# Blocks 0 and 1 of a graph attention layer: a running maximum over two halves of eight tiles

### What does this kernel compute?

```python
# x: (8, 2048, 512) f32, adj: (8, 2048, 2048) int32, symmetric, with a full diagonal
h = relu(layernorm(x))                              # eps 1e-5
s_src, s_dst = h @ w_src, h @ w_dst                 # one number for each node
scores = leaky_relu(s_src[:, :, None] + s_dst[:, None, :] + b, 0.2)
scores = where(adj + eye == 0, -inf, scores)
attn = softmax(scores, axis=-1)
out = x + attn @ h
```

### What does the change do?

For blocks 0 and 1 the softmax runs in two rounds. The maximum over tiles 0 to 7 gives a first gate, with which those eight tiles are scored, exponentiated and multiplied. The search goes on over tiles 8 to 15 and gives the final gate. Between the two halves, the partial sums that lie in PSUM are scaled in place by the exponential of the difference of the two gates: the four main banks by ScalarE, the rest with the row sums by VectorE. There are now six gate rounds where there were four. In block 0 the gate of tiles 0 to 3 and 8 to 11 is added by TensorE in a PSUM bank, that of the other eight by a DMA. TensorE makes six low parts of h where it made eight, two of them between units, and VectorE five pairs where it made four. The first unit is no longer taken in two halves of its columns, and the orders of all engines through blocks 0 and 1 are written out.

```diff
+    HEAD = T // 2
+    FLASHED = 2
+    ROUNDS = Q + FLASHED
-    ACT_OPENS_0 = [4, 5, 6]
-    DVE_OPENS_0 = [0, 1, 2, 3, 7]
-    H_HI_ACT = [0, 1, 2]
-    H_HI_CAST = [3, 4, 5, 6, 7]
+    ACT_OPENS_0 = [4, 5, 6, 7]
+    DVE_OPENS_0 = [0, 1, 2, 3]
+    H_HI_ACT = [0, 1]
+    H_HI_CAST = [2, 3, 4, 5, 6, 7]
-    PE_LO = [0, 1, 2, 3, 4, 5, 6, 7]
-    DVE_LO = [4, 5, 6, 7]
+    PE_LO = [0, 1, 2, 3, 4, 5]
+    DVE_LO = [3, 4, 5, 6, 7]
+    GATED_BY_PE = [0, 1, 2, 3, 8, 9, 10, 11]
+    GATED_BY_DMA = [1, 3]
-    SINGLES = 4
+    SINGLES = 2
...
             pool.wait_ge(consts_ready, CONSTS)
-            for n in range(4):
-                norm_scalars(n)
+            norm_scalars(0)
             load_adj(0, 0)
+            norm_scalars(1)
+            norm_scalars(2)
+            norm_scalars(3)
+            norm_scalars(4)
             load_adj(0, 1)
...
+            def set_fade(b):
+                act.wait_ge(gate_step_ready, b + 1)
+                nc.scalar.activation(fade[:, b, :], gate_step[:, b, :], ACT.Exp).then_inc(fade_ready, 1)
+
+            def fade_main(n):
+
+                b, w = n // W, n % W
+                if w < W - 1:
+                    act.wait_ge(head_main_done, (W - 1) * b + w + 1)
+                else:
+                    act.wait_ge(unit_done, T * b + HEAD)
+                act.wait_ge(fade_ready, b + 1)
+                product = acc[n % BANKS][:, 0:MAIN]
+                nc.scalar.activation(product, product, ACT.Copy, scale=fade[:, b, w:w + 1]).then_inc(main_faded, 1)
...
+            take_gate_row(0)
+            take_s_row(1)
+            high_half(0)
+            exponentials(0)
+            high_half(1)
+            exponentials(1)
+            exponentials(2)
+            exponentials(3)
+            open_pair(0, 4)
+            open_pair(0, 5)
+            low_part_of_h(4)
+            high_halves(1)
...
+            def fade_rest(b):
+                dve.wait_ge(head_rest_done, b + 1)
+                dve.wait_ge(fade_ready, b + 1)
+                rest = acc_rest[:, 0:rest_at(W)].rearrange("p (w c) -> p w c", w=W)
+                nc.vector.tensor_tensor(rest, rest, fade[:, b, :].rearrange("p (w c) -> p w c", c=1).broadcast_to([P, W, REST + 1]),
+                                        ALU.mult).then_inc(rest_faded, 1)
...
+            search(0, 3)
             sum_dot(11, 0)
+            fold(0)
             sum_dot(12, 0)
             sum_dot(13, 0)
+            gates(0)
             sum_dot(14, 0)
             sum_dot(15, 0)
+            score_unit(0)
+            set_d_steep(slice(HEAD, T))
+            score_unit(1)
+            make_masks(0, 2)
+            score_unit(2)
+            low_half(0)
+            score_unit(3)
+            low_half(1)
+            low_part_of_h(3)
+            low_part_of_h(4)
+            search(0, 4)
+            make_masks(0, 3)
+            search(0, 5)
+            low_halves(1)
...
+            def gate_tile(t):
+                wait_side_bank(pe, "gate", t)
+                bank = side_bank("gate", t)
+                r = gate_round(0, t)
+                pe.wait_ge(mask_ready, t // GROUP + 1)
+                pe.wait_ge(gate_ready, 2 * (r + 1))
+                nc.tensor.matmul(bank[:, 0:C], ident_h[:, 0, :], masks(0)[:, t, :], start=True, stop=False)
                 for w in range(W):
-                    last = nc.tensor.matmul(turn_ps[:, w, :], gate[:, w:w + 1].broadcast_to([P, P]), ident_h[:, 0, :],
+                    last = nc.tensor.matmul(bank[:, w * P:(w + 1) * P], gate[:, r, w:w + 1].broadcast_to([P, P]),
+                                            ident_h[:, 0, :], start=False, stop=w == W - 1)
+                last.then_inc(tile_gated, 1)
...
+            spread_gate(0)
+            gate_tile(0)
+            gate_tile(1)
             spread_s(1)
-            for u in range(Q * T):
+            gate_tile(2)
+            gate_tile(3)
+            multiply(0)
+            sum_h_lo(4)
+            multiply(1)
+            sum_h_lo(5)
+            multiply(2)
+            multiply(3)
+            turn_best(1)
+            multiply(4)
+            spread_gate(1)
+            gate_tile(8)
+            gate_tile(9)
+            multiply(5)
+            gate_tile(10)
+            gate_tile(11)
+            multiply(6)
+            turn_best(2)
+            multiply(7)
+            spread_gate(2)
+            multiply(8)
...
```

More of the change, by code:

```diff
@@ L69, in gnn_layer @@
[L69 to L77, removed]
-    SINGLES = 4
+    SEARCH_AT = {(3, k): 2 * K + at for k, at in enumerate((-2, -1, 1, 2, 3, 3, 4, 4))}
@@ L79, in gnn_layer @@
+    MASK_AT = {(3, g): 2 * K + at for g, at in enumerate((-3, -1, 1, 2))}
+    SUM_S_AT = {2: (K, K + 1, K + 1, K + 2), 3: (2 * K, 2 * K + 1, 2 * K + 2, 2 * K + 2)}
+    NORM_BATCHES = [(k,) for k in range(K)]
+    SINGLES = 2
     S_AT = {2: 3, 3: 3}
@@ L297, in wait_h_lo, with last_round, gate_round, block_of @@
                 eng.wait_ge(h_lo_by_dve, DVE_LO.index(t // 2) + 1)
-        def units(n):
-            return n + 1
+        def last_round(b):
+            return 2 * b + 1 if b < FLASHED else b + FLASHED
+        def gate_round(b, j):
+            return 2 * b if b < FLASHED and j < HEAD else last_round(b)
+        def block_of(r):
+            return r // 2 if r < 2 * FLASHED else r - FLASHED
+        def first_round_of(r):
+            return r < 2 * FLASHED and r % 2 == 0
+        def closed_by_dve(b, j):
+            return b > 0 and j < GROUP
+        def closed_through(b, j):
+            return GROUP * (b - 1) + j + 1
+        def tiles_gated(j):
+            return GATED_BY_PE.index(j) + 1
+        def side_number(kind, m):
+            return [use[0:2] for use in SIDE].index((kind, m))
+        def side_bank(kind, m):
+            return acc[SIDE[side_number(kind, m)][2]]
+        def wait_side_bank(eng, kind, m):
+            n = side_number(kind, m)
+            before = [use for use in SIDE[:n] if use[2] == SIDE[n][2]]
+            if not before:
+                if SIDE[n][2] < W:
+                    eng.wait_ge(turned_dots_ready, len(TURNED))
+                return
+            kind, m = before[-1][0:2]
+            if kind == "gate":
+                eng.wait_ge(score_ready, m + 1)
+            else:
+                eng.wait_ge(h_lo_by_act, m + 1)
         def rest_at(w):
             return w * (REST + 1)
+        def dots_ps(k):
+            return acc[2 + k % DOT_BANKS][:, 0:2]
         block = ctx.enter_context(nc.Block())
@@ L469, in first_exponentials, with take_gate_row @@
[L469 to L478, removed]
+            def take_gate_row(r):
+                act.wait_ge(gate_spread, 2 * (r + 1))
+                if r >= 2:
+                    b = block_of(r - 2)
+                    groups = [g for g in range(G) if gate_round(b, GROUP * g) == r - 2]
+                    if b > 0 and 0 in groups:
+                        act.wait_ge(gated_ready, closed_through(b, GROUP - 1))
+                    for g in groups:
+                        if g in (GATED_BY_DMA if b == 0 else range(1, G)):
+                            act.wait_ge(gate_added[b][g], 16)
+                row = turn_ps[:, :, :].rearrange("p w i -> p (w i)")
+                nc.scalar.activation(gate_row[:, r % 2, 0, :], row, ACT.Copy).then_inc(gate_row_ready, 2)
@@ new lines, in _ @@
+            take_dots(1)
+            take_turned(2)
+            take_turned(3)
+            normalise(6)
+            normalise(7)
+            take_dots(2)
+            take_turned(4)
+            normalise(8)
+            take_dots(3)
+            normalise(9)
+            take_turned(5)
+            take_dots(4)
+            normalise(10)
+            take_turned(6)
+            normalise(11)
+            take_s_row(0)
+            take_turned(7)
+            take_dots(5)
+            normalise(12)
@@ L530, in _ @@
             open_pair(0, 5)
+            low_part_of_h(4)
+            high_halves(1)
             open_pair(0, 6)
[L532 to L544, removed]
+            open_pair(0, 7)
@@ new lines, in _ @@
+            high_halves(5)
+            open_pair(1, 4)
+            fade_main(0)
+            fade_main(1)
+            fade_main(2)
+            fade_main(3)
+            take_gate_row(2)
+            open_pair(1, 5)
+            open_pair(1, 6)
+            exponentials(12)
+            exponentials(13)
+            open_pair(1, 7)
+            high_halves(6)
+            exponentials(14)
+            exponentials(15)
+            high_halves(7)
+            exponentials(16)
+            exponentials(17)
@@ L545, in _ @@
+            exponentials(31)
+            high_halves(15)
+            take_gate_row(4)
+            for q in range(2 * K - AHEAD, PAIRS):
                 b, k = q // K, q % K
@@ L767, in _ @@
             nc.vector.memset(filler, 0.0).then_inc(filler_ready, 1)
-            for k in range(K):
-                norm_stats(k)
+            norm_stats(0)
+            norm_stats(1)
+            norm_stats(2)
```

(177 more changed lines are left out.)

510 lines of the change are left out of this document (255 added, 255 removed).

### What does the profiler show before the change?

How to read it: one execution, slowest core, us unless ns; L and a number is a source line. 1 busy time by engine, 2 the same in 40 slices (tenths; PEclk the granted TensorE clock), 3 DMA queues, 4 the chain that set the end, 5 groups by cost and what they waited for, 6 DMA issues and landing times.

```text
span 217.8 us, 4643 instructions; the slowest of 8 cores (216.5 to 217.8 us)
## 1 busy us (share of the span) xinstructions
PE 209.6 (96%) x1778; PEld 117.7 (54%) x1778; DVE 167.9 (77%) x309; ACT 139.4 (64%) x211; POOL 38.4 (18%) x69
## 2 busy tenths in 40 slices
PE   6999998899999999999999999999999999999992
PEld 2478753355555555555555555555555555555551
DVE  0698799898999999999994989999537896532014
ACT  3299879688899559968983849796418374441000
POOL 2378950350000056000001600000024000000000
PEclk9999999999999999999999999999999999999999
DMA  5997999999995019999610891200209920000005
GB/s 125 294 308 130 153 177 218 199 165 194 201 155 106 0 27 177 127 199 185 161 32 20 132 225 56 74 0 3 52 0 156 227 99 6 0 3 0 0 3 193
DMA packets 14570, 24.95 MB, mean 115 GB/s; under 512 B 1099, under 2 KB 8019, under 8 KB 14548
## 3 DMA queue, kind: packets, MB, share of 16 engines
q0 software_dynamic: 9472, 15.47, 44.8%
q1 hardware_dynamic: 4928, 9.18, 13.4%
q10 hardware_dynamic: 148, 0.01, 0.0%
HBM read 21.76 MB, written 4.20 MB: 119 GB/s over the span
## 4 chain that ended last, share of the span: by engine, by line
PE 63%; DVE 11%; issue 6%; ACT 3%; DVEq 1%; ACTq 0%
PE acc L953 18%; PE acc L948 18%; PE acc L949 18%; DVE score L725 3%; PE acc_rest L968 2%; PE acc_rest L972 2%; PE acc_rest L970 2%; DVE best L625 2%; ACT prob L487 1%; DVE h_lo L591 1%; ACT prob_hi L502 1%; DVE prob_lo L733 1%; ACT open_d L429 1%; DVE mask L603 1%; DVEq L86 0%
## 5 line engine op out<-in xcount | busy, mean ns | idle before, releaser
L949 PE MATMUL acc<-h_lo,prob_hi 128*128 128x460 f16 x256 | 91.5, 357 | 0.0
L948 PE MATMUL acc<-h_hi,prob_hi 128*128 128x460 f16 x256 | 91.4, 357 | 0.0
L953 PE MATMUL acc<-h_hi,prob_lo 128*128 128x460 f16 x256 | 90.7, 358 | 0.0
L487 ACT ACTIVATE prob<-score,dots 128x512 f32<-128x512 f32 x63 | 42.8, 715 | 21.8 <-DVE score L725 21.6
L740 DVE SCALAR_TENSOR_TENSOR prob_lo<-prob,prob_hi 128x1024 f16<-128x1024 f32 x30 | 36.6, 1221 | 12.6 <-ACT prob_hi L502 12.6
L502 ACT ACTIVATE prob_hi<-prob 128x1024 f16<-128x1024 f32 x30 | 31.7, 1057 | 16.4 <-PE acc L953 14.2
L953 PEld LDWEIGHTS acc<-h_hi,prob_lo 128*128 128x128 f16 x256 | 24.5, 97 | 25.2 <-DVE prob_lo L733 0.5
L349 POOL DMA_DIRECT2D mask<-gate_row x11 | 14.3, 1791 | 117.0 <-ACT gate_row L467 105.5
L949 PEld LDWEIGHTS acc<-h_lo,prob_hi 128*128 128x128 f16 x256 | 24.7, 97 | 18.8
L948 PEld LDWEIGHTS acc<-h_hi,prob_hi 128*128 128x128 f16 x256 | 24.7, 96 | 18.8
L429 ACT ACTIVATE open_d<-mask,dots 128x512 f16<-128x512 f16 x48 | 30.8, 706 | 1.2 <-DVE mask L603 1.2
(11 more groups left out here) (95 smaller groups left out, 201.3 us busy)
## 6 DMA issues: line engine op xcount, KB each, us to landing
mask<-in_adj POOLq DMA_DIRECT2D x16, 512.0 KB, 18.2
mask<-gate_row POOLq DMA_DIRECT2D x11, 512.0 KB, 8.9
x_sb<-in_x SPq DMA_DIRECT2D x8, 512.0 KB, 9.7
out<-x_sb SPq DMA_DIRECT2D x16, 256.0 KB, 3.0
h_hi<-h_full POOLq DMA_DIRECT2D x5, 256.0 KB, 12.1
s_row<-s_rows SPq DMA_DIRECT2D x2, 256.0 KB, 3.3
w_src_b<-in_w_src SPq DMA_DIRECT2D x1, 256.0 KB, 6.2
s_rows<-s_turned SPq DMA_DIRECT2D x2, 2.0 KB
```

Source lines behind the costliest of these rows:

```text
L487: nc.scalar.activation(prob[:, q % 2, half, :], score[:, q % 2, half, :], ACT.Exp, bias=dots[:, j, 0:1]).then_inc(prob_ready, 1)
L948: nc.tensor.matmul(out_main, p_hi, hi[:, 0:MAIN], start=start, stop=False)
L949: nc.tensor.matmul(out_main, p_hi, lo[:, 0:MAIN], start=False, stop=False)
L953: return nc.tensor.matmul(acc[(FIRST[b] + w) % BANKS][:, 0:MAIN], p_lo, hi[:, 0:MAIN], start=False, stop=stop)
```

### What were the times without the change?

| | us |
|---|---|
| time before, median of 3 runs (220.28 to 220.96) | 220.35 |
| the profiled execution's own span, slowest core (all cores 216.5 to 217.8) | 217.8 |
| TensorE busy | 209.6 (96%) |
| VectorE busy | 167.9 (77%) |
| ScalarE busy | 139.4 (64%) |
| first matmul of the product stream (line 948) starts | 42.45 |
| TensorE busy in 210 to 217.8, from which the stream's end is read (about 213.9) | 3.92 |
| VectorE: one search pass (line 625) | 0.69 |
| VectorE: one making of four masks (line 603) | 0.69 |
| VectorE: opening a pair of tiles (line 612) | 0.62 |
| VectorE's wait for the first mask, up to 23.85 | 1.25 |
| ScalarE: one opening of a tile (line 429) | 0.71 |
| a DMA that adds the gate to four masks, issue to landing | 8.9 |

### Did it help?

Slower: a run takes 2.6% more time than it did.

The change makes the kernel slower: 226.3 us (225.97 to 227.82, 4 runs) against 220.66 us (220.28 to 221.22, 4 runs) for the kernel before on the same chip, ratio 1.0263, 95% interval 1.0222 to 1.0304. The profiled execution has a span of 224.2 us on its slowest core, where the kernel before had 217.8, so 6.4 more.

A forecast was written before the change was run, and what follows sets the result against it. The prediction took TensorE's stream of 64 product units as the bound, with VectorE nearly as full. From 220.35 us it took 5.5 for the earlier start, added 4.9 of stream work and 1.5 of gaps: 221.2 us, range 218.0 to 224.5.

The forecast's parts named there:

- The stream starts near 37 us, 5.5 earlier: Before the first score: less VectorE search, mask, opening and gate work was to start TensorE's product stream 5.5 us earlier.
- 4.9 us go into the stream: TensorE's stream: four gate tiles (1.7 us), two low-part sums of h (2.3), two more gate turns and spreads (0.9).
- Gaps of about 1.5 us more: After the stream's first two units: TensorE idle about 1.5 us more, as VectorE and ScalarE get added work.
- The fades hide behind the other row blocks' products: Rescaling of partial sums between the two halves was to hide behind other row blocks' products; no separate cost was given.
- The strongest way to the other side: Low-part sums fall into start-up gaps; stream starts 6.3 us earlier, pays 3.9: about 218 us. Faster by over 0.3%: chance 0.30.

### Why was the prediction right about the direction and wrong about the size?

The kernel took 226.3 us, 5.6 more than before. Predicted were 221.2 us, with a range of 218.0 to 224.5, and slower as the likelier side. The main cause is this. The change moves work from in front of the product stream (the 64 units' matmuls) into its first units on all three engines, and the stream got 4.98 us longer for it (171.11 to 176.09 us from its first to its last main matmul). The earlier start that should have paid for this did not come: on the slowest cores the stream starts at 43.69 us, where it started at 42.45, and on the median core at 41.6, where it started at 41.9. It is the start by which the forecast missed: it had 5.5 us of gain there and 6.4 us of cost in the stream. The direction came out, but not by that sum: its gain was missing, and its cost was too high by 1.4 us.

- **"The stream starts near 37 us, 5.5 earlier": this step failed.** The sum counted the VectorE work that is no longer ahead of the first score and took it off the start in full. VectorE instead stood idle for 3.49 us at the dot products of the first eight tiles and for 1.26 us at the maximum that TensorE turns for the first gate. Both were late because TensorE ran at 1.2 GHz from 19 to 36 us: the change leaves out the idle matmuls (matmuls whose result nobody reads) between the opening's turns and dot products, and the turns and dot products alone did not keep the clock up. With 29 idle matmuls put back and nothing else changed the granted clock was 1.00, the two waits were 1.99 and 0.17 us, the median core's stream started at 39.8 us in place of 41.6, and the kernel took 223.69 us (ratio to before 1.0153, where the change alone has 1.0263). This is the only part of the loss that one edit gave back, about 1.1% of the time.
- **The rest of the missing start.** Even at full clock the start came 2.8 us later than predicted. On its slowest core VectorE still waited 1.99 us for the last of these dot products, which it had at 30.14 us, and then had a list of 8.3 us to its first score at 38.44. TensorE was busy for all of 19 to 36 us in that run, with 23 of the added matmuls ahead of the last dot products, so part of the 1.99 us may be their own cost. With the opening's load order of before put back alone the start stayed (41.5 against 41.6 us), but there the clock was down, and VectorE's gain ended in a wait of 4.1 us for the dot products. How the wait, the list and the loads share the 2.8 us at full clock is open.
- **"4.9 us go into the stream": the size came out by luck, the reasoning did not hold.** The stream grew by 4.98 us. The single terms were near: a low-part sum of h took 1.07 us where 1.13 was forecast, and two gate tiles stand 0.88 us ahead of the next unit where 0.86 was. But the step said that the stream is as long as TensorE's own list. With the two low-part sums cut short it stayed at 176.09 us, with the gate tiles cut short at 176.05, and the cut time came back as waits of 2.1 and 1.2 us for VectorE's low halves of the probabilities. With two of VectorE's low parts of h cut short it stayed at 176.09 as well, and with all of these cut at 176.03. Only when ScalarE's openings of block 0 were cut on top of that did it fall, to 174.54. (These are cores on which neither a load was late nor the clock fell in the stream; the others are no shorter.) So TensorE, VectorE and ScalarE have lists that end almost together. In the changed kernel itself ScalarE's ends last at unit 2: it never rests there, VectorE waits 0.28 us for its high halves, and TensorE is held up by 0.2 us. The kernel before had six of ScalarE's openings of block 0 behind it at 36.30 us, ahead of its stream.
- **"Gaps of about 1.5 us more": too large as a term.** TensorE's idle time in the stream was one wait of 0.4 us for the first low half, where the kernel before had one of 0.2. The supply was as tight as forecast, but TensorE's added work filled the gaps. The gaps and the 4.9 us were therefore two views of the same time and should not have been added.
- **"The fades hide behind the other row blocks' products": held.** TensorE shows no wait at unit 8 or unit 24, where the sums scaled by ScalarE are taken up again; the scaling of one bank took 0.62 us (median of eight).
- **The strongest way to the other side** was that the low-part sums fall into gaps and the start comes 6.3 us earlier for 3.9 us of cost; by the prediction's own terms that cost would be 4.9 + 1.5 - 2.3 = 4.1. The first half held: the low-part sums fill time in which TensorE would otherwise have waited. It brought nothing, since the stream is as long without them, and the earlier start did not come.

What the runs leave open: with all three lists cut the stream still was 3.4 us longer than before, with 2.2 us of waits for VectorE in it. That VectorE's list, with the searches and low parts now behind the start, would hold it there is read from these waits and was not tested by a further cut. Nor was ScalarE's list cut alone; by TensorE's matmuls it could have brought 0.2 us at unit 2, an estimate from the distances of two starts (0.41 and 0.21 us).

The Trainium skill, in "TensorE: Matmul & The Clock Gate", section "The HAM clock gate (the "warmup" mystery)", says that the throttled state is the default and that activity lifts it. By that page, leaving the idle matmuls out puts the clock at risk, and this trace agrees: 0.50 without them, 1.00 with them. No run here separates the turns from the dot products, so which of them let the clock fall is open.

The Trainium skill, in "Perfetto Trace Analysis", section "Identifying the Most-Contended Engine", advises to optimise the most-contended engine first, and takes the busy share as its measure for VectorE and ScalarE, but not for TensorE. In the first 10 us of the stream ScalarE was busy for 10.00 us and VectorE for 9.72, and the runs agree with that order: the cut on VectorE alone took nothing off the stream, and the cut that shortened it was the one that took in ScalarE. Over the whole span the shares stand the other way, 64% for ScalarE and 74% for VectorE.

### What carries over to other kernels?

When work is moved from the wait in front of a stream into the stream, count it on every engine that feeds the stream and not only on the one that the profile shows full: the longest of these lists sets the time, and a cut that meets a second list of the same length brings nothing (2.1 us of matmuls cut, stream 176.09 us as before the cut). It can even cost: on three of eight cores the wait that took the place of these matmuls was followed by a fall of the clock, and the stream was 1.7 us longer. Before counting on an earlier start, follow what the first product waits for on each engine, for taking work from one of them only helps until the next wait. And idle matmuls that look like waste may hold the clock: see what the granted clock does in the stretch before they are taken out.

### What did the runs show of the hardware that was not expected?

TensorE's granted clock fell to 0.50 near 19 us in a stretch where its rows show it nearly always busy: 8.82 of 10 us from 10 to 20, with three waits of 0.6, 0.5 and 0.2 us. Its work there was turns, dot products and 16 idle matmuls; from 20 to 30 us it was turns, dot products and one spread of the row terms, busy for 10.00 of 10 us. A busy row of TensorE therefore does not say that its clock is safe. Once down, the clock stayed at 0.50 through turns and dot products that followed each other without a gap, and came back at 36.3 us on this core, in the second of the four low-part sums that follow them.

How long it stayed down differed between the cores of one execution, and the cores on which it stayed down longest started their stream last. In the changed kernel these were cores 4 and 6 (down from 19.2 to 36.3 us, stream from 43.69 and 42.63 us); on the other six it was down from 20 or 21 to 34 or 35 us and the stream started at 41.2 to 42.5 us.

The clock also fell within the stream, after a short wait and in dense work. With the two low-part sums cut short TensorE waited 2.1 us at unit 2 on every core. On cores 5, 6 and 7 the clock was then 0.50 for a stretch (core 5: 50.3 to 53.7 us) although TensorE was busy throughout, and the stream took 177.7 to 177.8 us in place of 176.1; on the other five it stayed at 1.00.
